# GpSimd makes half of the low part of the down weights in both expert layers

### What does this kernel compute?

```python
# layer 0: 8 experts, top 2, hidden 512
w_t = jnp.sum(jnp.where(sel == e, top_scores, 0.0), axis=-1)
xe = xf * w_t[:, None]
h = jnp.square(jax.nn.relu(xe @ wu.T))
acc = acc + h @ wd.T
...
# layer 1: 12 experts, top 3, hidden 1024
h = jax.nn.gelu(jnp.einsum('bsd,edh->ebsh', x, Wup) + bup[:, None, None, :], approximate=False)
y = jnp.einsum('ebsh,ehd->ebsd', h, Wdown) + bdown[:, None, None, :]
return jnp.einsum('bse,ebsd->bsd', cw, y)
```

### What does the change do?

The low part of the second half of the down weights is made by GpSimd for every slot but the first two of each layer. GpSimd does it for slot j+2 after it has issued the stores of slot j and before it waits for their landing. The part that VectorE made is taken out of its list. A new semaphore `down_rest` counts GpSimd's halves, and both the next load of the raw buffer and TensorE's down product wait for it as well. The first halves, and both halves of the first two slots, stay on VectorE.

```diff
                 def load_down(j, par):
                     e = expert(j)
                     if not isinstance(j, int) or j >= RAWS[i]:
-                        hold(M["down_ready"], 2 * j + (2 - 2 * RAWS[i]))
+                        hold(M["down_ready"], j + (1 - RAWS[i]))
+                        hold(M["down_rest"], j + (1 - RAWS[i]))
...
                 def down(j, par):
-                    pe.wait_ge(M["down_ready"], 2 * j + 2)
+                    pe.wait_ge(M["down_ready"], j + 1)
+                    pe.wait_ge(M["down_rest"], j + 1)
...
             def results(i):
 
                 M = moe[i]
+                HALF = KC * LAYERS[i]["H"] // 2
                 pool.sem_inc(M["y_out"], 2)
+                pool.sem_inc(M["down_rest"], 2)
...
+                def low_down(t, par):
+                    cols = slice(HALF, 2 * HALF)
+                    pool.wait_ge(M["down_high"], 4 * t + (2 * par + 6))
+                    pool.tensor_tensor(wdn[par][:, 1, cols], raw(i, 1, par)[:, cols], wdn[par][:, 0, cols].bitcast(F32),
+                                       ALU.subtract).then_inc(M["down_rest"], 1)
+
-                def store(t, par, n=BT // P):
+                def store(t, par, n=BT // P, more=True):
...
+                    if more:
+                        low_down(t, par)
                     pool.wait_ge(M["y_stored"], 64 * t + 32 * (par + 1) if n > 1 else 16 * PB + 16 * (2 * t + par + 1))
                     pool.sem_inc(M["y_out"], 1)
...
                 for j in range(PB, NB):
-                    store(j // 2, j % 2, 1)
+                    store(j // 2, j % 2, 1, more=(j < NB - 2))
...
                 def low_down(j, par, half):
                     cols = slice(half * HALF, (half + 1) * HALF)
                     dve.wait_ge(M["down_high"], 2 * j + (half + 1))
-                    dve.tensor_tensor(wdn[par][:, 1, cols], raw(i, 1, par)[:, cols], wdn[par][:, 0, cols].bitcast(F32),
-                                      ALU.subtract).then_inc(M["down_ready"], 1)
+                    last = dve.tensor_tensor(wdn[par][:, 1, cols], raw(i, 1, par)[:, cols], wdn[par][:, 0, cols].bitcast(F32),
+                                             ALU.subtract)
+                    if half or not (isinstance(j, int) and j < 2):
+                        last.then_inc(M["down_ready"], 1)
...
                             if down:
-                                low_down(j + 1, 1 - par, half)
+                                if half == 0 or (isinstance(j, int) and j < 1):
+                                    low_down(j + 1, 1 - par, half)
```

More of the change, by code:

```diff
@@ L296, in build @@
                 "up_even", "up_odd", "down_even", "down_odd", "x_even", "x_odd",
-                "x_set", "xt_psum", "x_high", "xT_ready", "up_high", "up_ready", "down_high", "down_ready",
+                "x_set", "xt_psum", "x_high", "xT_ready", "up_high", "up_ready", "down_high", "down_ready", "down_rest",
                 "up_psum", "h_raw", "h_ready", "y_psum", "y_ready", "dest_ready", "y_out", "y_stored") + (
```

### What did one profiled run look like?

One profiled execution on the slowest core, in us unless ns is written; L12 is line 12 of the kernel. 1 busy time (PEld: TensorE's weight loads), 2 busy tenths in 40 slices (PEclk: granted clock), 3 DMA queues, 4 the chain that ended last, 5 costly groups with the idle time before them and its releaser, 6 DMA issues.

```text
span 1165.4 us, 21101 instructions
## 1 busy us (share of the span) xinstructions
PE 935.6 (80%) x6458; PEld 751.8 (65%) x6458; DVE 778.8 (67%) x1916; ACT 573.8 (49%) x1103; POOL 305.7 (26%) x273
## 2 busy tenths in 40 slices
PE   4959607999944599989989862399999999999983
PEld 2535506999821344554555531399999999999983
DVE  2374647999945546565565225389899898978882
ACT  0524306788711034543545410367676766766672
POOL 1005050333320102130524243113333242432121
PEclk9766758999975577987988865699999999998997
DMA  7002047777753654370541013677888878788872
GB/s 221 28 1 74 0 167 212 243 234 230 235 199 100 81 128 73 94 126 37 143 79 44 34 56 133 211 225 219 236 230 234 240 223 232 230 225 241 248 229 59
DMA packets 131712, 182.27 MB, mean 156 GB/s; under 512 B 16802, under 2 KB 95715, under 8 KB 131651
## 3 DMA queue, kind: packets, MB, share of 16 engines
q1 hardware_dynamic: 113938, 153.06, 45.6%
q0 software_dynamic: 14208, 23.67, 8.5%
q10 hardware_dynamic: 3504, 4.80, 1.1%
HBM read 140.78 MB, written 40.35 MB: 155 GB/s over the span
## 4 chain that ended last, share of the span: by engine, by line
PE 55%; DVE 15%; DMA 11%; issue 8%; ACT 5%; POOL 3%; SPq 2%; DVEq 0%; POOLq 0%; ACTq 0%
PE bank L867 14%; PE bank L881 13%; PE oacc L697 4%; DMA wraw_down<-in_L_ffn_Wdown 3%; PE sT L686 3%; DMA token_y<-ysb,desti 3%; PE spair L667 2%; DVE wup L1500 2%; PE spare L714 2%; DVE wdn L1506 2%; PE spare L764 2%; PE bank L621 2%; PE spair L671 1%; PE spare L722 1%; DMA qst<-qk_rows 1%
## 5 line engine op out<-in xcount | busy, mean ns | idle before, releaser
L867 PE MATMUL bank<-xT,wup 128*128 128x256 f32 (+1 forms) x2232 | 280.9, 286 | 14.6 <-DVE xT L1512 14.6
L867 PEld LDWEIGHTS bank<-xT,wup 128*128 128x128 f32 x2232 | 275.1, 198 | 18.1 <-DVE xT L1512 12.8
L881 PE MATMUL bank<-wdn,hid 128*128 128x256 f32 x1884 | 243.1, 288 | 6.7 <-DVE wdn L1506 6.7
L881 PEld LDWEIGHTS bank<-wdn,hid 128*128 128x128 f32 x1884 | 232.7, 194 | 7.0 <-DVE wdn L1506 7.0
L1175 POOL DMA_INDIRECT out<-ysb,desti x59 | 119.5, 2025 | 303.1 <-ACT ysb L1014 271.9
L998 ACT ACTIVATE hraw<-bank,bup 128x256 f32<-128x256 f32 (+1 forms) x280 | 107.6, 440 | 88.8 <-PE bank L867 88.6
L1621 DVE TENSOR_REDUCE nm<-spair 128x2 f32<-128x1024 f32 (+3 forms) x128 | 100.9, 820 | 70.0 <-PE spair L671 69.5
L971 ACT ACTIVATE wup<-wraw_up 128x1024 fp32r<-128x1024 f32 (+1 forms) x116 | 96.4, 882 | 58.6 <-DMA wraw_up<-in_up 58.6
L1060 ACT ACTIVATE pT<-sT 128x384 f32<-128x384 f32 (+1 forms) x192 | 91.9, 524 | 66.4 <-PE sT L686 65.5
L1506 DVE TENSOR_TENSOR wdn<-wraw_down,wdn 128x1024 fp32r<-128x1024 f32 (+1 forms) x116 | 114.9, 1006 | 11.1 <-ACT wdn L978 10.6
L1520 DVE TENSOR_TENSOR hid<-hraw,hid 128x512 fp32r<-128x512 f32 (+1 forms) x186 | 113.5, 610 | 6.4
(11 more groups left out here) (209 smaller groups left out, 1138.7 us busy)
## 6 DMA issues: line engine op xcount, KB each, us to landing
wraw_up<-in_up SPq DMA_DIRECT2D x35, 1024.0 KB, 5.1
wraw_down<-in_L_ffn_Wdown SPq DMA_DIRECT2D x35, 1024.0 KB, 5.8
wraw_up<-in_up SPq DMA_DIRECT2D x23, 512.0 KB, 3.9
wraw_down<-in_dn SPq DMA_DIRECT2D x23, 512.0 KB, 4.4
xsc<-sorted_x SPq DMA_DIRECT2D x40, 264.0 KB, 3.0
kst<-qk_rows SPq DMA_DIRECT2D x48, 128.0 KB, 4.4
qst<-qk_rows SPq DMA_DIRECT2D x48, 128.0 KB, 7.0
bdn<-in_L_ffn_bdown SPq DMA_DIRECT2D x35, 128.0 KB, 5.0
```

What stands on the lines that cost most here:

```text
L867: last = pe.matmul(bank[1 + ch][:, m * W:(m + 1) * W], wup[par][:, w, c * L["H"] + h * P:c * L["H"] + (h + 1) * P], xT[par][:, v, c * W:(c ...
L881: last = pe.matmul(bank[5 + par][:, t * D:(t + 1) * D], hid[par][:, v, (h * n + t) * P:(h * n + t + 1) * P], wdn[par][:, w, h * D:(h + 1) ...
```

### How fast was the old version?

| | |
|---|---|
| median of 3 runs | 1166.75 us |
| profiled execution | 1167.16 us, span 1165.4 us |
| busy in the span | PE 935.6, DVE 778.8, ACT 573.8, POOL 305.7 us |
| layer 0, 240 to 280 us of the span | PE 38.01, DVE 38.29, ACT 32.91, POOL 13.42 of 40 us |
| layer 1, slots of 256, 840 to 880 us | PE 40.00, DVE 35.36, ACT 25.61, POOL 13.21 of 40 us |
| layer 1, slots of 128, 1080 to 1120 us | PE 37.22, DVE 33.36, ACT 28.02, POOL 7.69 of 40 us |

### What was expected?

Bounds: TensorE in layer 1's long slots, the single raw buffer's round in its short slots, the store loop and VectorE's weight subtractions in layer 0. 0, plus 8 and minus 3 gave plus 5 to 6 us: 1172.5 us (1164 to 1182).

### What happened to the run time?

Run time went up by 2.1%.

The median is 1189.45 us (1182.91 to 1191.07, 4 runs) against 1166.24 us before (1163.44 to 1166.86, 4 runs): slower, ratio 1.0209, interval 1.0169 to 1.0250. The profiled execution took 1182.91 us with a span of 1181.0 us; it is the fastest of the four.

The account below looks back on a forecast made before the run.

Parts of the forecast that it names:

- Long slots of layer 1: Layer 1, long slots: TensorE's matmuls are the chain, VectorE loses 1.22 us off the path, later refill hidden; 0.
- GpSimd's subtraction: GpSimd's low half, after its store issues: about 2.38 us for the same shape, about as long as the stores' landing.
- Short slots of layer 1: Layer 1, short slots: single raw buffer's round grows 0.9 to 1.0 us; 8 or 9 times 0.95, plus 8 us.
- Layer 0: Layer 0: VectorE loses about 0.65 us a slot; 1 us off long slots, 2 us off short ones, minus 3 us.
- The sum: Whole kernel: plus 8, minus 3, so plus 5 to 6 us, 1172.5 us.
- its risk: Layer 1, long slots: GpSimd's subtraction slower beside a busy VectorE, so the raw buffer's cover may be lost; no size given.
- Its strongest way to the other side: Layer 0 follows VectorE, gives back 0.65 us in 21 slots, 13 us; layer 1's tail grows by 5; 1159 us.

### Why was the prediction wrong?

The forecast was 1172.5 us (1164 to 1182): slower, by 5 to 6 us. The change made the kernel slower by 23 us, to 1189.45 us. The direction was right, the size was not, and the time lies outside the range. (The ratios below are to runs of the kernel before taken beside each run, with medians of 1161.1 to 1163.4 us.)

**The main cause: VectorE stands still while GpSimd subtracts.** In the long slots of layer 1 (24 slots of 256 tokens, where TensorE had been busy for all of the time) a VectorE subtraction of 0.69 us took 4.05 us beside GpSimd's 3.00 us. In 7 of the 22 slots looked at it was a cast of 0.42 us that took 2.6 to 3.0 us. VectorE gave away 1.22 us a slot and lost 3.0 us in the mean. Its busy time rose from 35.36 to 39.23 of 40 us, TensorE's fell from 40.00 to 37.55, and a slot went from 12.03 to 12.67 us: 14.3 us over 22 slots, the largest part of the loss. It goes slot by slot: where the cast was held, by 2.2 us, a slot kept to 11.94 us; where the subtraction was, by 3.4 us, it took 12.9 to 13.1 us. Of the waits of VectorE in that stretch only one kind had counted before, 20.8 us for the stores' landing; after the change it has 0.3 us of waits in all, so it sets the pace by its own list, held operations included. The chain of waits says the same: over these 22 slots it was TensorE's matmuls alone before, and VectorE's list for some 244 of 278.8 us after.

The rival is that GpSimd's half comes later, so that the next load of the single raw buffer goes out 2.7 us after the last store issue and not 1.0. It did, but the load is nowhere on the chain of the long slots, and ScalarE, its first user, waited 3.1 us for it in 270 us. Two runs bear the main cause out. With a spare GpSimd subtraction that nothing waits for added to the kernel before, the kernel took 1200.14 us, ratio 1.0335; VectorE was held in every slot, in the short slots in the very subtraction that the load waits for. With 57 writes of one element a partition in place of GpSimd's subtraction, GpSimd was busy for 2.35 us at the same place, the next load still went out a microsecond later than before, VectorE's casts and subtractions took 0.42 to 0.50 and 0.69 us in the long slots, and a long slot took 12.01 us (whole kernel 1162.10 us, ratio 0.9976). What separates that run from the change is chiefly the holding. The load's lateness was smaller in it, by 0.7 us against the last store issue and by up to 1.9 us against the high half; what the rest would cost beside a free VectorE was not measured. With no GpSimd subtraction, and its signal given only when the stores had landed, a long slot took 13.43 us, but half of that run's chain is the stores' landing and none of it the load, so it doesn't price the lateness either.

The Trainium skill has the rule: on the page "SBUF — State Buffer", in the section "Who interferes with whom", it says that "A DVE instruction with two SBUF inputs contends with a GpSimd instruction that reads SBUF", and that casts can contend too; whichever is issued first has the shared ports for its whole instruction, and the other blocks. The trace agrees on which operations are held: a subtraction of two SBUF tiles (4.05 us for 0.69) and a cast from SBUF to SBUF (2.6 to 3.0 us for 0.42), while in layer 0 a subtraction with one input in PSUM kept its 0.68 us where it overlapped GpSimd's 1.30 us. It does not bear out the order and the length: in the 15 long slots in which the subtraction was held, the profile has it start 0.5 us before GpSimd's, and it lost 3.4 us, more than GpSimd's 3.0 us.

Point by point:

- Long slots of layer 1, put at 0, since TensorE is the chain there and VectorE only loses 1.22 us off the path. This step failed. It had no term for what GpSimd's subtraction does to VectorE's operations, and VectorE had only 4.6 us of 40 to spare. Measured: 3.0 us a slot of holding, and plus 14.3 us. What the step did look at came out: the raw buffer is refilled 1.7 us later against the last store issue (forecast: 1.5 to 2 us), and the stage hides it.
- GpSimd's subtraction, put at 2.38 us by the four of that shape in the attention stage. It took 2.89 us in the mean, 3.0 us in the long slots and 2.6 us in the short ones. A small miss; that GpSimd is held by VectorE in its turn would explain it, but is not shown.
- Short slots of layer 1, put at plus 8 us: 8 or 9 rounds of the single raw buffer, each longer by 0.95 us. Right. In these slots (128 tokens) the round is load, high part, low part, load again; it went from 9.8 to about 10.9 us, and the stretch from 112.29 to 121.07 us. The trace has seven rounds on the chain and not 8 or 9, so the two terms miss a little in opposite ways. With the change made in nine of these slots alone the kernel took 1172.21 us, ratio 1.0084, or plus 9.8 us. The load goes out 2.93 us after the high half and not 1.82. It is the second cause of the loss.
- Layer 0, put at minus 3 us, since VectorE sheds 0.65 us a slot. Wrong in sign in the trace. VectorE's other half, which runs at the same moment, took 1.38 to 1.53 us for 0.68 beside GpSimd's 1.30 us in the long slots, and 1.7 to 2.0 us in the short ones, so that it shed nothing: over 80 us of span its 24 half subtractions of 0.682 us, busy for 15.4 us, became 12 of 1.465 us, 17.6 us. Layer 0 grew by 4.3 us. With the change in layer 0 alone the whole took 1163.98 us, ratio 1.0018 with an interval of 0.9989 to 1.0048, so the times neither confirm nor exclude those 4 us.
- The sum: 14.3, 8.8 and 4.3 us make 27.4 us in the stretches that the change touches, by two single traces; the medians differ by 23.2 us.
- What the forecast called its risk, a GpSimd subtraction that is slower beside a busy VectorE, looked at the wrong victim. GpSimd's lost 0.6 us in the long slots; VectorE lost 3.0 us a slot.
- Its strongest way to the other side, layer 0 following VectorE, needed VectorE to shed those 0.65 us (21 times 0.65 is 13.65 us, not 13); it shed nothing.
- The relief that the change was to give is small even undisturbed: with GpSimd's subtraction left out and 26 small writes in its place (1.44 us) the kernel took 1157.52 us, ratio 0.9967.

What stays open: why the kernel is slower (1171.84 us, ratio 1.0080) where GpSimd makes no subtraction and signals at once that the load may go, while with 26 small writes ahead of that signal it is not. In its long slots of 14.7 us and more the next 1 MB load was issued before GpSimd had issued the last store, and that store landed 5.3 to 5.8 us after its issue for 2.5 in the kernel before; but with the signal given at the landing there were slots as long, so the order of load and store alone is not shown to be the cause.

### What carries over to other kernels?

Work that is moved from VectorE to GpSimd is free only if VectorE runs nothing from SBUF that contends with it at that time: read off the timeline which VectorE operations will lie beside it and whether they are casts or have two SBUF inputs, and charge them with about GpSimd's whole duration. Here 1.22 us of relief was paid with 3.0 us, and it cost time in a stage where VectorE was off the path before. And where a buffer has one copy, every operation between its load and its release is on the load's round, so a slower engine for one of them is paid in full as soon as the stage is bound by that round.

### What did the runs show of the hardware that was not expected?

- A VectorE subtraction that the profile has start 0.5 us before GpSimd's was held all the same, 4.05 us for 0.69.
- Writes of one element a partition by GpSimd are cheap in a row (57 in 2.35 us, one every 41 ns) and don't hold a VectorE subtraction (0.69 us beside them). In the short slots they did hold a 128x256 cast, up to 1.51 us for 0.28; in the long ones a 128x512 cast took 0.42 to 0.50 us for 0.42.
- 48 empty instructions in GpSimd's list took no measurable time: the load behind them went out 1.66 us after the high half with and without them. They are no means to delay a signal.
- GpSimd's subtraction took 2.14 us in the mean for 128x1024 (1.89 to 2.49) where it read one tile twice and wrote another, 2.38 us in the attention stage, and 3.00 us in the changed kernel's long slots beside VectorE.
